# 244 small bf16 products of constants on TensorE in a twelve-stage decoder kernel

## The chip, the cores and the metric

One Trainium2 chip. The kernel runs as one program on all 8 cores of it (cores 0 to 3 on one die, 4 to 7 on the other); each core takes 4 of the 32 sequences and never speaks to another. The metric is the device time in microseconds of the slowest core, a median of several runs; less is better.

## The reference

Four decoder layers over `x` (32 x 128 x 128, float32), each with self-attention, cross-attention to a context of 77 tokens, and a feed-forward part. The twelve parts are all different. Every one is added to `x` and normalised:

```
x = _layernorm(x + _L0_attn_ref(x, ...))      # l0a: fp16-rounded attention, one head
x = _layernorm(x + _L0_xattn_ref(x, ctx))     # l0x: 16 heads of 8
x = _layernorm(x + _L0_ffn_ref(x, ...))       # l0f: routed experts
...                                           # l1a, l1x: 16 heads of 64; l1f: 8-bit GELU MLP
x = _layernorm(x + _L2_attn_ref(x, ...))      # l2a: kernelised (linear) attention
x = _layernorm(x + _L2_xattn_ref(x, ctx, ..)) # l2x: cross-attention with a bias per head
...                                           # l2f: experts; l3a: cumulative linear attention
x = _layernorm(x + _L3_xattn_ref(ctx, x, ..)) # l3x: a small transformer of its own
x = _layernorm(x + _L3_ffn_ref(x, ...))       # l3f: quantised gated MLP
```

l2a, which the argument is mostly about, is `y = eq @ (ekᵀ v) / (eq · sum ek)` per head, with `eq`, `ek` the exponentials of the projections less their row maxima, and then `y @ Wo + bo`. Nothing of what is computed changes.

## The kernel before

A core's 4 sequences ("tokens" in the code: tiles of 128 x 128) stay in SBUF as the tile `w_x` from the first stage to the last. A stage is one of the twelve parts. Most stages work in two **lanes** of two sequences each (`l2a0`, `l2a1`), the feed-forward parts and l3x in four. Each lane has four banks of PSUM (`bank00` to `bank03` for lane 0, `bank10` to `bank13` for lane 1). One bank holds 512 float32 columns; a lane of two sequences uses the lower 256 (`0:GT`) of them.

Each engine's program for each lane is a Python generator that stops at every `yield`; `Core.run` goes through the table `ORDER[engine]`, a hand-held list of words such as `l2a0*4`, and lets the named lane go one step on for each word. So the order of the instructions on each engine is fixed by that table, and every engine works strictly in that order: a step that is not ready holds up everything behind it. Only waits on semaphores tie the engines to one another. A stage's first step on an engine waits until the buffers of the stage two before it are given back: SyncE waits for all engines to be through with that stage, clears its semaphores (line 2414) and then issues the loads of the weights that take its place (line 2418).

Steps that the text speaks of, with their lines in the profile: in every lane-wise stage TensorE turns x of a lane with two transposes, the step `pe_turn` (L316), and writes nothing before x of that lane has been written (`w_x`, DVE, L339 or L1664). In l0a follow the projections (L380 to L384), the scores (L392), the transposes of the weights (L398) and their product with v (L405). In l2a: projections q, k, v (L1855, each with a bias row added by a bf16 product of constants, L2379), kv and sums (L1863, L1864), transposes of eq (L1868), heads (L1875, L1876), transposes of y (L1883), output product (L1889). l2x begins with x's transposes (L640), its v (L641), its q (L647) and k (L589). From k GpSimd makes `l2x_kspread` (POOL, L532), and that comes ahead of the reciprocal root of lane 0's, later lane 1's norm of l2a (POOL, L1656 and L1658) in GpSimd's order. l3x ends for each sequence with the products L2146, L2149, L2152 and the pair L2155, L2156, between which ScalarE copies (L2178, L2181, L2184) stand; l3f has transposes L2271 and L2280 and products L2274, L2275, L2285.

A product of float32 tiles takes TensorE two instructions, each twice as long per column as one of bf16. The feed-forward stages before (`l1f0` to `l1f3`) reach into l2a's time, as all neighbouring stages overlap.

Of the kernel before, what the change touches and what calls it, by code (L numbers as in the profile page):

```python
# [22 lines left out]
P = 128  # L23
# [46 lines left out]
class Core:  # L70
# [41 lines left out]
    def run(self, engine, eng):  # L112
# [23 lines left out]
        l1a1*6 l1a0*2 l1a1 l1a0*5 l1a1 l1a0 l1a1*5 l1x0 l1a1 l1x0*3 l1x1 l1x0 l1x1*2 l1x0 l1a1 l1x0*2 l1x1
        l1x0*3 l1x1 l1x0*3 l1x1*3 l1x0 l1x1 l1x0 l1x1*2 l1x0 l1x1*4 l1f0 l1x1 l1f0 l1x1 l1x0*7 l1f1*2 l1x1*4
        l1f0 l1x1*3 l1f1 l1f0 l1x0 l1f1 l1f2 l1x1 l1f2 l2a0 l1f3*2 l2a0 l1f2 l2a0 l1f2 l1f3 l2a0 l1f3 l2a0
        l1f0 l2a0 l2a1 l2x0 l2a1 l1f1 l2x0 l2a1 l2x0 l2a1 l2x0 l2x1 l2a1 l2x0 l2a1 l2x1 l1f2 l2x0 l2x1 l2x0*2
        l2x1*3 l2x0*2 l2x1 l1f3 l2x0*3 l2x1 l2x0 l2a0 l2x0*5 l2x1*5 l2a1 l2x1 l2x0*2 l2x1*7 l2x0*5 l2x1 l2x0  # L140
# [202 lines left out]
def quantized_attention(core):  # L343
# [2290 lines left out]
```

## Time and profile before

| | us |
|---|---|
| median of 3 runs | 468.32 |
| lowest, highest | 466.66, 469.42 |
| span of the profiled execution (its slowest core, core 2) | 467.5 |
| spans of the eight cores in that execution | 460.0 to 467.5 |
| instructions in the profile, core 2 | 8369, of them 2884 products |

The profile is one execution of its own; its span is 0.8 us under the median of the three runs. Views used: the page, with busy time per engine and the clock that was granted to TensorE in 40 slices (1.00 stands for 2.4 GHz, 0.50 for 1.2 GHz); the table of windows, which gives the same for chosen stretches; the timeline, which lists instructions in order of time, with the idle time of the engine ahead of each and what ended it; and the chain that ended last, which is followed back from the last instruction.

### The profile page before, as it was taken

The page shows a single profiled execution, that of the slowest core. Times are in us where ns is not written, and L with a number is a line of the kernel's source. Part 1 is how long each engine was busy: PE and PEld are TensorE (multiplying, and loading weights), DVE is VectorE, ACT ScalarE, POOL GpSimd, SP SyncE. Part 2 cuts the span into 40 slices and gives each one's busy share as a digit, 9 for nine tenths or more (in the row PEclk, how much of TensorE's full clock was granted, in tenths as well). Part 3 has the DMA queues.
Part 4 walks back from the last instruction along what each step waited for, and adds up shares of the span by engine and source line. Part 5 has one row for each costly group of instructions (what it writes and reads, how often), then busy time and mean ns, then how long its engine had stood idle before and what let it go on. Part 6 is the DMA issues. An engine that isn't in the chain of part 4 may idle for free.

```text
span 467.5 us, 8369 instructions; the slowest of 8 cores (460.0 to 467.5 us)
## 1 busy us (share of the span) xinstructions
PE 389.0 (83%) x2884; PEld 310.0 (66%) x2884; DVE 334.1 (71%) x955; ACT 233.1 (50%) x660; POOL 127.2 (27%) x223
## 2 busy tenths in 40 slices
PE   2388977989999899987468797899999999878845
PEld 2246556766878778866256554588988898866613
DVE  3987878767968666599885568455476465689787
ACT  1346666368766667697232469572321212432432
POOL 4234120149003350123545334100010003122443
PEclk9877978999999999999765889889999999999956
DMA  7700310005000000200170004400500004000000
GB/s 197 247 1 1 66 37 2 0 2 181 3 0 1 2 1 0 86 1 2 38 223 1 1 1 126 146 1 0 181 1 1 1 1 106 0 3 0 1 1 22
DMA packets 10239, 19.75 MB, mean 42 GB/s; under 512 B 2518, under 2 KB 6646, under 8 KB 9686
## 3 DMA queue, kind: packets, MB, share of 16 engines
q1 hardware_dynamic: 9008, 18.23, 12.6%
q10 hardware_dynamic: 1190, 0.99, 0.9%
q8 instruction: 23, 0.38, 0.3%
q14 instruction: 18, 0.15, 0.1%
HBM read 18.95 MB, written 0.26 MB: 41 GB/s over the span
## 4 chain that ended last, share of the span: by engine, by line
PE 58%; DVE 20%; ACT 11%; issue 5%; DMA 2%; POOL 1%; POOLq 1%; ACTq 1%; DVEq 1%; SPq 0%
PE bank L866 5%; PE bank L854 4%; PE bank L855 4%; PE bank L1129 4%; PE bank L1119 4%; PE bank L1216 4%; PE bank L1139 4%; PE bank L615 3%; PE bank L1160 3%; PE bank L1199 3%; PE bank L602 3%; ACT l1a_e L1295 2%; PE bank L632 2%; DMA w_rows<-in_rows 2%; PE bank L1177 2%
## 5 line engine op out<-in xcount | busy, mean ns | idle before, releaser
L899 ACT ACTIVATE l2f_sg<-bank 128x256 f32<-128x256 f32 x32 | 11.6, 382 | 25.7 <-PE bank L855 25.7
L948 DVE TENSOR_TENSOR l2f_h<-l2f_sg,bank 128x256 f32<-128x256 f32 x32 | 12.8, 418 | 15.0 <-ACT l2f_sg L899 14.8
L1295 ACT ACTIVATE l1a_e<-bank,l1a_top 128x128 f32<-128x128 f32 x64 | 18.1, 423 | 4.7 <-DVE l1a_top L1390 4.7
L855 PE MATMUL bank<-l2f_xT,l2f_w_l2f_w 128*128 128x256 f32 x64 | 19.9, 395 | 0.0
L854 PE MATMUL bank<-l2f_xT,l2f_w_l2f_w 128*128 128x256 f32 x64 | 19.7, 391 | 0.0
L866 PEld LDWEIGHTS bank<-l2f_w_l2f_w,l2f_h 128*128 128x128 f32 x128 | 18.3, 195 | 1.9 <-DVE l2f_h L948 0.5
L866 PE MATMUL bank<-l2f_w_l2f_w,l2f_h 128*128 128x128 f32 x128 | 18.8, 279 | 0.4 <-DVE l2f_h L948 0.3
L705 ACT ACTIVATE l2x_e<-l2x_e,l2x_top 128x77 f32<-128x77 f32 x64 | 16.7, 349 | 1.8 <-DVE l2x_top L742 1.7
L1392 DVE TENSOR_TENSOR l3a_w<-bank,w_const 128x512 f32<-128x512 f32 x16 | 10.2, 684 | 9.3 <-PE bank L1160 9.1
L1295 ACT ACTIVATE l1x_e<-bank,l1x_top 128x77 f32<-128x77 f32 x64 | 15.1, 365 | 3.0 <-DVE l1x_top L1390 3.0
L705 ACT ACTIVATE l0x_e<-bank,l0x_top 128x77 f32<-128x77 f32 x64 | 14.6, 357 | 2.9 <-DVE l0x_top L742 2.8
L1199 PEld LDWEIGHTS bank<-l3a_v,l3a_w 128*128 128x128 f32 x128 | 14.7, 192 | 0.5 <-issue 0.5
L1199 PE MATMUL bank<-l3a_v,l3a_w 128*128 128x65 f32 x128 | 14.8, 274 | 0.0
L532 POOL TENSOR_TENSOR l0x_kspread<-l0x_kT,w_const 128x1232 f32<-128x1232 f32 x4 | 9.0, 2256 | 21.0 <-DVE bias_parts L2461 14.3
L1287 ACT ACTIVATE l3a_v<-bank 128x512 f32<-128x512 f32 x8 | 4.8, 598 | 19.9 <-PE bank L1139 19.9
L532 POOL TENSOR_TENSOR l2x_kspread<-l2x_kT,w_const 128x1232 f32<-128x1232 f32 x4 | 9.0, 2258 | 19.4 <-ACT l2x_kT L684 19.4
L1390 DVE TENSOR_REDUCE l1a_top<-bank 128x4 f32<-128x512 f32 x16 | 10.2, 686 | 5.4 <-PE bank L1165 5.3
L855 PEld LDWEIGHTS bank<-l2f_xT,l2f_w_l2f_w 128*128 128x128 f32 x64 | 12.6, 196 | 1.8
L615 PE MATMUL bank<-w_ident,l0x_e 128*77 128x128 f32 x64 | 11.1, 333 | 2.6 <-ACT l0x_e L705 2.6
L316 PE MATMUL bank<-w_ident,w_x 128*128 128x128 f32 x16 | 4.5, 390 | 10.5 <-DMA w_x<-in_x 5.8
L1656 POOL TENSOR_SCALAR l1x_n_ve<-l1x_n_mv 128x1 f32<-128x1 f32 x8 | 2.1, 266 | 39.8 <-DVE l1x_n_mv L1639 39.6
L1302 ACT ACTIVATE l1a_w<-bank 128x512 f32<-128x512 f32 x16 | 9.3, 638 | 7.2 <-PE bank L1177 7.2
(520 smaller groups left out, 1242.6 us busy)
## 6 DMA issues: line engine op xcount, KB each, us to landing
l2x_fb<-in_fside SPq DMA_DIRECT2D x4, 616.0 KB, 9.4
l2f_w_l2f_w<-in_l2f_w SPq DMA_DIRECT2D x1, 2048.0 KB, 10.9
w_l1a_qkv<-in_l1a_qkv SPq DMA_DIRECT2D x1, 1536.0 KB, 10.7
l1x_w_l1x_wkv<-in_l1x_wkv SPq DMA_DIRECT2D x1, 1024.0 KB, 8.7
l2f_w_l2f_w<-in_l2f_w SPq DMA_DIRECT2D x1, 1024.0 KB, 13.0
l1f_w_l1f_wide<-in_l1f_wide SPq DMA_DIRECT2D x1, 960.0 KB, 6.8
w_l1a_out<-in_l1a_out SPq DMA_DIRECT2D x1, 512.0 KB, 12.2
w_l1f_w<-in_l1f_w SPq DMA_DIRECT2D x2, 256.0 KB, 11.5
```

Source lines behind the costliest of these rows:

```text
L532: pool.tensor_tensor(kspread[:, p], kT[:, p, :].unsqueeze(1).to_broadcast([P, HEADS, S2]), core.mask_h8.unsqueeze(2).to_broadcast([P, HEAD ...
L615: last = pe.transpose(bank[p][c][0:S2, j * T:(j + 1) * T], e[:, p, 4 * j + c, :], core.ident)
L705: last = act.activation(e[:, p, h, :], src, ACT.Exp, bias=top[:, p, h:h + 1])
L854: pe.matmul(pg(c, p)[0:m, :], wg, res.xT[:, p, :], start=True, stop=True)
L855: pe.matmul(pu(c, p)[0:m, :], wu, res.xT[:, p, :], start=True, stop=True).then_inc(hidden_done[p], 1)
L866: last = pe.matmul(ybank(y, p)[:, b * D:(b + 1) * D], h[:, p, c % buffers, b * T:(b + 1) * T], w, start=(k == 0 and b == 0), stop=(k == le ...
L1119: last = pe.matmul(bank[p][Q[half]][:, (c % 4) * T:(c % 4 + 1) * T], wq[:, c * 128:(c + 1) * 128], xT[:, p, :], start=True, stop=True)
L1129: last = pe.matmul(bank[p][KB[half]][:, (c % 4) * K:(c % 4 + 1) * K], wk[:, c * 128:(c + 1) * 128], src, start=True, stop=True)
L1139: pe.matmul(bank[p][V[half]][0:K, :], src, wv[:, half * 512:(half + 1) * 512], start=True, stop=True).then_inc(v_done, 1)
L1199: last = pe.matmul(bank[p][OB[c]][:, (h - h0) * (HD + 1):(h - h0 + 1) * (HD + 1)], w[:, p, place[h], :], v[:, p, h, :], start=True, stop=True)
L1216: last = pe.matmul(bank[p][Y][:, 0:D], (oT[:, p] if soft else oT)[:, c, :], wo[:, c, :], start=(c == 0), stop=(c == 7 and not bias_row))
L1295: last = act.activation(e[:, p, h, :], scores_in(p, c)[:, h - h0, :], ACT.Exp, bias=top[:, p, h:h + 1])
```

## The change

A constant tile `spinning` (128 x 256, bf16, all ones) is set once by VectorE at the start. TensorE multiplies it with itself, in products of 128 x 128 weights by 256 columns, into the upper half of a bank whose lower half the lane owns. Nothing reads the result, and no other step waits for it. The products wait for nothing but the tile itself and, at the head of l2a, for the bank to be free (x of the second-last stage written, which is long done by then). They are generator steps of their own (`spins`), two products a step, and the table for TensorE has the words that place them; with those words taken out it holds the same steps in the same order as before. The tables of the other engines are only broken into lines otherwise.

There are 80 of them in l0a (40 a lane), 84 in l2a (42 a lane), 40 in l3x and 40 in l3f (10 a sequence each).

```diff
+    def spin(self, pe, bank, n=2):
+        for _ in range(n):
+            pe.matmul(bank[:, GT:2 * GT], self.spinning[:, 0:P], self.spinning[:, :], start=True, stop=True)
+
+    def spins(self, pe, bank, steps):
+        for _ in range(steps):
+            yield
+            self.spin(pe, bank)
...
 # l0a, TensorE
+        pe.wait_ge(core.spinning_ready, 1)
+        core.spin(pe, pq[p])
+        yield from core.spins(pe, pq[p], 4)
+        yield
         res.pe_turn(pe, p, pa[p])
+        yield from core.spins(pe, pq[p], 4)
...
         last.then_inc(scores_done, 1)
+        yield from core.spins(pe, pq[p], 9)
...
         last.then_inc(a_turned, 1)
+        yield from core.spins(pe, ps[p], 2)
...
 # l2a, TensorE
+        st.wait_written(pe, st.index - 2, B - LANES + p + 1)
+        core.spin(pe, pq[p])
+        yield from core.spins(pe, pq[p], 11)
+        yield
         core.wait_load(pe, "const")
         core.wait_load(pe, "l2a")
         res.pe_turn(pe, p, pa[p])
+        yield from core.spins(pe, pq[p], 3)
...
         last.then_inc(heads_done, 1)
+        yield from core.spins(pe, pk[p], 4)
...
         last.then_inc(y_turned, 1)
+        yield from core.spins(pe, pq[p], 2)
...
 # l3x, TensorE, behind each small product of the second half
+        yield from core.spins(pe, first(t), 1)
...
 # l3f, TensorE
         pe.transpose(gates[t][:, 0:T], q1.t[:, t, 0, :], core.ident).then_inc(a_turned, 1)
+        yield from core.spins(pe, ups[t], 2)
...
         last.then_inc(h_turned, 1)
+        yield from core.spins(pe, ups[t], 3)
...
 # first_steps, VectorE
     dve.memset(core.warm[:, :], 0.0).then_inc(core.warm_ready, 1)
+    dve.memset(core.spinning[:, :], 1.0).then_inc(core.spinning_ready, 1)
```

The lines of the file move down: what is L316 in the profile is L329 in the new order, L1889 is L1916, L2379 is L2422, L1855 is L1880, L589 is L609, and in l3x L2141, L2146, L2149, L2152, L2155 and L2156 are L2176, L2183, L2187, L2191, L2195 and L2196. The products of constants are L102.

TensorE's row where lane 0 of l2a ends and lane 1 begins, before:

```order
L1757 MATMUL bank13<-rounded,l1f_hT_192 128x128 x4
L1883 MATMUL bank02<-w_ident,l2a_y_214 128x128 x2
L1889 MATMUL bank00<-l2a_w_l2a_wo_200,l2a_yT_215 128x128 x2
L2379 MATMUL bank00<-bias_parts,pick 128x256
L316 MATMUL bank10<-w_ident,w_x 128x128 x2
L589 MATMUL bank03<-w_cT,l2x_w_l2x_wk_217 128x77
L1855 MATMUL bank11<-l2a_w_l2a_wq_197,l2a_xT_201 128x128 x2
```

The same place on TensorE now:

```order
L102 MATMUL bank02<-spinning 128x256 x6
L1777 MATMUL bank13<-rounded,l1f_hT_192 128x128 x4
L102 MATMUL bank02<-spinning 128x256 x2
L1909 MATMUL bank02<-w_ident,l2a_y_214 128x128 x2
L102 MATMUL bank01<-spinning 128x256 x4
L1916 MATMUL bank00<-l2a_w_l2a_wo_200,l2a_yT_215 128x128 x2
L2422 MATMUL bank00<-bias_parts,pick 128x256
L102 MATMUL bank11<-spinning 128x256 x24
L329 MATMUL bank10<-w_ident,w_x 128x128 x2
L609 MATMUL bank03<-w_cT,l2x_w_l2x_wk_217 128x77
L102 MATMUL bank11<-spinning 128x256 x6
L1880 MATMUL bank11<-l2a_w_l2a_wq_197,l2a_xT_201 128x128 x2
```

24 products now stand between the end of lane 0 and the transposes of lane 1, and 6 more behind l2x's k; 24 and 6 stand in the same way ahead of and behind the transposes of lane 0.

TensorE's row in the tail of l3x, where the last three sequences pass through the small products, before:

```order
L2149 MATMUL bank03<-l3x_zT_306,l3x_w_l3x_d1_287 128x128
L2141 MATMUL bank10<-w_ident,l3x_y_302 128x128
L2155 MATMUL bank00<-l3x_y_302,w_ident 128x128
L2156 MATMUL bank00<-l3x_w_l3x_d2_293,l3x_zT_306 128x128
L2152 MATMUL bank02<-l3x_h_307,l3x_w_l3x_e2_292 64x128
L2146 MATMUL bank11<-l3x_yT_305,l3x_w_l3x_e1_286 64x128
L2155 MATMUL bank02<-l3x_y_302,w_ident 128x128
```

The same place on TensorE now:

```order
L2187 MATMUL bank03<-l3x_zT_306,l3x_w_l3x_d1_287 128x128
L2176 MATMUL bank10<-w_ident,l3x_y_302 128x128
L102 MATMUL bank02<-spinning 128x256 x2
L102 MATMUL bank11<-spinning 128x256 x2
L102 MATMUL bank01<-spinning 128x256 x2
L2195 MATMUL bank00<-l3x_y_302,w_ident 128x128
L2196 MATMUL bank00<-l3x_w_l3x_d2_293,l3x_zT_306 128x128
L2191 MATMUL bank02<-l3x_h_307,l3x_w_l3x_e2_292 64x128
L2183 MATMUL bank11<-l3x_yT_305,l3x_w_l3x_e1_286 64x128
L102 MATMUL bank03<-spinning 128x256 x2
L102 MATMUL bank10<-spinning 128x256 x2
L2195 MATMUL bank02<-l3x_y_302,w_ident 128x128
```

Pairs of products stand behind almost every real one; three pairs meet ahead of the first L2195.

## Rows read from the trace of the kernel before

**Rows 1.** The page: span, busy time of TensorE and VectorE, granted clock in 40 slices.
```profile
span 467.5 us, 8369 instructions; the slowest of 8 cores (460.0 to 467.5 us)
...
PEclk9877978999999999999765889889999999999956
```

**Rows 2.** Windows, core 2: length, busy us (instructions) of each engine, granted clock, DMA.
```profile
19.80:30.00 10.20, 6.00 (x20) 3.43 (x21) 8.26 (x23) 2.27 (x8) 6.72 (x7) 0.50 0.07 28
...
228.00:238.20 10.20, 5.50 (x22) 3.88 (x22) 8.33 (x23) 2.27 (x5) 4.52 (x11) 0.50 0.56 130
241.60:255.30 13.70, 11.31 (x56) 9.81 (x54) 8.71 (x25) 2.26 (x6) 7.98 (x11) 0.50 0.12 50
265.50:272.30 6.80, 6.62 (x16) 4.25 (x17) 3.54 (x9) 3.71 (x16) 3.09 (x3) 0.50 0.00 0
...
446.40:460.10 13.70, 9.10 (x28) 3.93 (x28) 12.16 (x42) 5.59 (x10) 3.91 (x13) 0.50 0.00 1
```

**Rows 3.** Timeline of TensorE, core 2: start, us, line, tiles; bf16 products of 256 columns.
```profile
14.46 0.27 PE L2379 MATMUL bank<-bias_parts,pick 96*128 96x256 bf16 x1
14.57 0.28 PE L392 MATMUL bank<-l0a_k,l0a_q 128*128 128x128 f16 x2
...
253.14 0.42 PE L2379 MATMUL bank<-bias_parts,pick 96*128 96x256 bf16 x1
253.36 1.06 PE L1855 MATMUL bank<-l2a_w_l2a_wk,l2a_xT 128*128 128x128 f32 x4
```

**Rows 4.** Timeline of TensorE in l0a and the start of l0x.
```profile
19.84 0.40 PE L398 MATMUL bank<-ident,l0a_a 128*128 128x128 f16 x2 [2.46 <-DVE l0a_a L461]
...
24.56 0.45 PE L640 MATMUL bank<-w_ident,w_x 128*128 128x128 f32 x1 [3.45 <-DVE w_x L339]
...
25.89 0.77 PE L647 MATMUL bank<-l0x_xT,l0x_w_l0x_wq 128*128 128x128 f32 x2 [0.24 <-ACT l0x_xT L688]
...
31.01 0.46 PE L647 MATMUL bank<-l0x_xT,l0x_w_l0x_wq 128*128 128x128 f32 x2 [0.26 <-DVE w_x L339]
```

**Rows 5.** Timeline of TensorE, lane 0 of l2a; the last is lane 1's.
```profile
232.62 0.66 PE L316 MATMUL bank<-w_ident,w_x 128*128 128x128 f32 x2 [4.16 <-DMA l2a_w_l2a_wo<-in_l2a_wo]
...
248.58 0.69 PE L1883 MATMUL bank<-w_ident,l2a_y 128*128 128x128 f32 x2 [0.71 <-DVE l2a_y L1940]
249.74 1.22 PE L1889 MATMUL bank<-l2a_w_l2a_wo,l2a_yT 128*128 128x128 f32 x4 [0.47 <-ACT l2a_yT L1910]
...
261.84 0.61 PE L1889 MATMUL bank<-l2a_w_l2a_wo,l2a_yT 128*128 128x128 f32 x4
```

**Rows 6.** Timeline of all engines: lane 1 of l2a begins.
```profile
250.32 0.35 DVE L1664 TENSOR_SCALAR w_x<-l1f_r,l1f_n_mv,l1f_n_rstd 128x128 f32<-128x128 f32 x1 [0.77 <-POOL l1f_n_rstd L1658]
...
250.96 0.64 PE L316 MATMUL bank<-w_ident,w_x 128*128 128x128 f32 x2
...
252.73 2.26 POOL L532 TENSOR_TENSOR l2x_kspread<-l2x_kT,w_const 128x1232 f32<-128x1232 f32 x1 [2.44 <-ACT l2x_kT L684]
```

**Rows 7.** Timeline of all engines: lane 1 of l2a ends.
```profile
263.58 0.25 DVE L1639 BATCH_NORM_AGGREGATE l2a_res_mv<-l2a_res_bn 128x2 f32<-128x6 f32 x2
263.91 0.23 POOL L1656 TENSOR_SCALAR l2a_res_ve<-l2a_res_mv 128x2 f32<-128x2 f32 x1
...
265.63 0.80 PE L647 MATMUL bank<-l2x_xT,l2x_w_l2x_wq 128*128 128x128 f32 x2 [1.85 <-DVE w_x L339]
```

**Rows 8.** Windows of core 6: the stretch in which core 2 was at half the clock.
```profile
core 6 of [0, 1, 2, 3, 4, 5, 6, 7], span 462.1 us
...
263.90:270.70 6.80, 5.86 (x37) 3.77 (x37) 5.84 (x12) 6.05 (x22) 2.82 (x3) 1.00 0.00 0
```

**Rows 9.** Windows of core 2: the tail of l3x.
```profile
433.30:445.10 11.80, 10.12 (x62) 7.50 (x62) 8.87 (x34) 5.18 (x17) 6.51 (x16) 1.00 0.00 1
```

**Rows 10.** Timeline of all engines, core 2, the tail of l3x.
```profile
441.17 0.43 PE L2152 MATMUL bank<-l3x_h,l3x_w_l3x_e 128*64 128x128 f32 x2 [0.26 <-ACT l3x_h L2181]
...
445.17 0.30 DVE L1635 BATCH_NORM_STATS2 l3x_n_bn<-bank 128x6 f32<-128x128 f32 x1 [0.30 <-PE bank L2156]
```

More of the change, by code:

```diff
@@ L136 @@
[L136 to L140, printed above, removed]
@@ L149 @@
+        l3x1 l3x2 l3x1 l3x2 l3x0*2 l3x1 l3x2 l3x0 l3x1 l3x2 l3x1 l3x2 l3x3*3 l3x2*2 l3x3*2 l3x2*2 l3x1
+        l3x3*5 l3f0*4 l3f1*2 l3f2 l3x2 l3f1*2 l3f2*2 l3f3*3 l3f2 l3f3 l3f0*2 l3f1*4 l3f0*3 l3f2*4 l3x3 l3f0
+        l3f1*2 l3f2 l3f3*3 l3f2 l3f3*3""",
     "scalar": """
@@ new lines @@
+        l1f1*2 l1f2 l1f1 l1x1 l1f2 l1f0 l1f2 l1x0 l1f1 l1x1*2 l1f3 l1f2 l1f0 l1f1 l1f3*3 l1f2 l1f3 l1f2*2
+        l1f0 l1f2 l1f3 l2a0 l1f3*3 l2a0 l1f2 l2a0 l1f3 l1f2 l1f3 l2a0 l2a1 l2a0 l2x0 l2a1 l2x0 l2a1 l1f1
+        l2x1 l2x0*2 l2a1 l2x0*2 l1f2 l2a1 l2x0 l2x1 l2x0*2 l2x1*5 l2x0 l1f3 l2x1 l2x0*3 l2x1 l2x0*3 l2x1
+        l2x0 l2x1 l2a0 l2a1 l2x0 l2x1 l2x0*2 l2x1*8 l2x0*2 l2x1*2 l2x0*2 l2x1 l2x0 l2x1 l2f0 l2x1 l2f0 l2f1
+        l2f0 l2f1 l2f0*2 l2f1 l2f0 l2x0 l2f0 l2x1 l2f0*2 l2f1 l2f0*2 l2f1 l2f0 l2f1 l2f0 l2f1 l2f0 l2f1*2
@@ L200 @@
+        l3x1 l3x2 l3x0 l3x3 l3x2 l3a1 l3x0 l3x1 l3x3 l3x2 l3x1 l3x3 l3x1 l3x2 l3x3 l3x2 l3x3 l3x0 l3x3 l3x1
+        l3x0*2 l3x1 l3x2 l3x1 l3x0 l3x2 l3x3 l3x1 l3x2 l3f0 l3x3 l3x2 l3f0 l3x3 l3x0 l3f1 l3f2 l3f1 l3x3
+        l3f2 l3f3 l3f0 l3x1 l3x2 l3f3 l3f0 l3f1*2 l3f2 l3f0 l3f1 l3f2 l3f3 l3f2 l3f3 l3f0 l3f3 l3f1 l3f2
+        l3f0 l3x3 l3f3 l3f1 l3f2 l3f0 l3f3 l3f1 l3f2 l3f3""",
 }
@@ L2073, in wide, with first, second @@
         return core.bank[t // G][2 * (t % G) + u][:, 2 * T:4 * T]
+    def first(t):
+        return core.bank[t // G][2 * (t % G)]
+    def second(t):
+        return core.bank[t // G][2 * (t % G) + 1]
     def flat(name):
@@ L2138, in _ @@
             m.pe_output(pe, t, y[:, t, 0, :] if k else core.x[:, t, :])
+            if k == 1:
+                yield from core.spins(pe, second(t), 1)
             yield
@@ L2141, in _ @@
             pe.transpose(area(t, 0), y[:, t, 0, :], core.ident).then_inc(turned[k], 1)
+            if k == 1:
+                yield from core.spins(pe, second(t), 1)
             yield
@@ L2149, in _ @@
         pe.matmul(area(t, 2), w["l3x_d1"][:, :], zT[:, t, :], start=True, stop=True).then_inc(h_done, 1)
+        yield from core.spins(pe, first(t), 1)
         yield
@@ L2152, in _ @@
         pe.matmul(area(t, 3)[0:BN, :], w["l3x_e2"][:, :], h[:, t, :], start=True, stop=True).then_inc(z2_done, 1)
+        yield from core.spins(pe, second(t), 1)
         yield
@@ L2373, in set_up @@
     core.filled, core.first_filled = nc.alloc_semaphore("filled"), nc.alloc_semaphore("first_filled")
+    core.spinning, core.spinning_ready = core.sb("spinning", [P, GT], BF16), nc.alloc_semaphore("spinning_ready")
     core.warm, core.warm_ready = core.sb("warm", [P, 1]), nc.alloc_semaphore("warm_ready")
```

91 lines of the change are left out of this document (43 added, 48 removed).

## The prediction, made before the change was run

> **What bounds the kernel now.** I read four views, in this order. The page first [rows 1]: the span is 467.5 us on core 2, and the line PEclk shows where TensorE was granted less than its full clock. The low digits stand in l0a (around slice 3), around the border of l1f and l2a (slices 20 to 22), here and there in l0x and l2x, and at the very end (l3f). Then the table of windows [rows 2], which says how long and how deep: 10.2 us at 0.50 in l0a, 10.2 and 13.7 us in l2a, 6.8 us at the start of l2x, 13.7 us in l3f, all at 1.2 GHz. Beside each it shows what else was busy. That decides what a faster TensorE is worth there. In l3f VectorE is busy 12.16 of 13.70 us while TensorE has 9.10 at half speed, so TensorE waits for VectorE and its clock is nearly free. In the second stretch of l2a TensorE is busy 11.31 of 13.70 us at half the clock, and VectorE 8.71: here the clock costs something. At 265.5 TensorE is busy 6.62 of 6.80: there it is the bound. Third the timeline, for what each wait of TensorE ends on, and last the chain, to see that these steps are on the way to the end. What went ahead of each low stretch is a wait of TensorE for others: 2.46 and 3.45 us in l0a [rows 4], 4.16 us for a weight in l2a [rows 5].
>
> The change fills such waits with products, so that the clock is granted. Two things decide: whether the products fit in the waits, and whether the work that they speed up is on the path.
>
> **Price of one product.** No such product is in the trace, but the bias row of l2a is bf16 with 256 columns: at half the clock the next instruction starts 0.22 us behind it (253.14 to 253.36), at full clock 0.11 us behind (14.46 to 14.57) [rows 3]. I take 0.107 at full and 0.213 at half, what 256 columns are at 2.4 and 1.2 GHz. 24 of them are 2.57 us or 5.1 us.
>
> **l0a (80 products).** The 40 around the projections lie under the loads and under VectorE's work on the constants; TensorE begins these steps early and is not waited for. The 18 behind the scores take 1.93 us in a wait of 2.46, the 14 behind lane 0's product 1.5 us in a wait of 3.45 [rows 4]; both fit, and the clock should not fall at 19.8. On the path in that stretch are two pairs of fp16 steps (0.40 at half, 0.28 at full [rows 3, 4]), L640 with L641 (0.45 before L641 can follow, about half of it at full clock) and L647 (0.77 against 0.46 at 31.01). That is 0.24 + 0.4 + 0.31, near 1.0 us. Six products (0.64 us) stand between L641 and L647, in a place with 0.24 us of wait, and cost about 0.2. Sum: **-0.8 us**, bounds 0 (on core 5 and others the clock may be full anyway) and -1.5.
>
> **l2a, lane 0 (42 products).** The first 24 start where the wait of 4.16 us begins, at 228.46 + the clearing of the semaphores. On core 2 the clock has fallen at 228.0 [rows 2]; if it rises part of the way through (I assume after some 13 of them) they take 2.8 + 1.2 = 4.0 us and end at the same time as the wait: cost 0. If it doesn't rise, 5.1 us, and lane 0 starts 1 us late. Then L316, the 8-bit MLP's product and the projections run at full clock; VectorE is fed about 0.5 us earlier and is then busy without a break up to 244.7, so it keeps 0.5. Behind the heads come 6 + 2 products in a wait of 0.71 us that stands behind a product of the MLP [rows 5]; the clock is low again there (there is nothing to fill the wait for eq and ek), so 8 x 0.213 = 1.7 us, which eats the 0.5 and leaves L1883 about where it was. If they bring the clock back, L1889 takes 0.61 instead of 1.22 [rows 5]. Lane 0's output comes about 0.9 us early, at 250.2.
>
> **l2a, lane 1: the loss.** The next 24 products stand directly behind lane 0's output. x of lane 1 is written at 250.32 + 0.35 and its transposes started at 250.96, with no idle time ahead [rows 6]. There is no wait here for the products to fill. They run from 250.2 to 252.7 at full clock, so lane 1 starts 1.7 us late. Faster transposes and k give back 0.4. k goes to GpSimd's `l2x_kspread` of 2.26 us, which started at 252.73 [rows 6]: it starts 1.3 us late, and behind it in GpSimd's order stands the norm of lane 0, which releases x for l2x. So all of l2x's start moves by 1.3. Queued behind the 24 products are also lane 1's projections; they have 6 more products ahead (0.64) but run at 0.53 us instead of 1.06 each, and come out even. At lane 1's end 2 + 6 + 4 more products stand between its heads and its output (1.28 us), in a row of steps that had next to no wait. Lane 1's moments were ready at 263.83 and GpSimd took them at 263.91, a slack of 0.08 [rows 7]. So the last wait of l2a, TensorE's for x at 265.63 [rows 7], ends 1.3 + 1.28 - 0.1 = **+2.5 us** later. Bounds: 24 products at half the clock are 2.57 us more, and with a late lane 0 another 1, so +6; and a gain, next paragraph.
>
> **l2x.** On core 2 the clock fell at 265.5 and TensorE was the bound for 6.8 us; core 6 in the same place had 1.00 [rows 2, 8]. Twelve more products ahead of the wait may keep the clock: worth up to 3.4 us on a core like core 2 and nothing on one like core 6. As the slowest core is counted, and another core takes its place, I put this at 0 and let it stand for the lower bound (-1 for l2a and l2x together).
>
> **l3x (40 products).** The clock is full there before, so nothing can be won. Up to 433 VectorE is the bound. In the tail TensorE is busy 10.12 of 11.80 us [rows 9], on the path, with waits like the 0.26 us for ScalarE's copy [rows 10]. 17 pairs stand there, 3.64 us. Idle time is 1.68 us, so they cost at most 2.0. I take **+1.3**: I went along the rows, hid each pair in the wait ahead of the next instruction where there is one, and let the rest add up; most of it comes where three pairs meet. VectorE waits for the last of these steps (0.30 us, at 445.17 [rows 10]), and nothing later catches up. Lower bound +0.3.
>
> **l3f (40 products).** Pairs and sixes stand in the waits for ScalarE's copies; at half clock they'd cost some tenths, at full clock the transposes and products around them get it back. VectorE is busy 12.16 of 13.70 us [rows 2]. **0**, bounds -0.8 and +0.8.
>
> **Sum.** -0.8 + 2.5 + 1.3 + 0 = +3.0 us on a span of 467.5. Against the median of 468.32 that is **471.3 us** (+0.6%). 0.5% (2.3 us) is about what a measurement of this kernel can tell from no change.
>
> **Rivals.**
> *The clock never rises in time.* If the products at the head of lane 0 all run at half clock and those of lane 1 as well, l2a costs 1 + 2.6 more: 474.9. For it: on core 2 it needs the rise after 13 of 24 products, and the point where the clock may change lies elsewhere on every core. Against: the products stand back to back, and such a piece raised the clock in l2a at 255.3 before [rows 2].
> *The dips go.* Slower steps are won back because the clock stays full where nothing was meant: core 2's stretch at 265.5, worth 3.4 us. 471.3 - 3.4 = 467.9, no change to be seen. For it: cores 2 and 6 differ by 5.4 us in span, and this stretch is one of few in which their clocks differ [rows 1, 8]. Against: seven other cores still have the +3.0, and they end at most a few us earlier.
> *The waits hide all.* If lane 1 of l2a had been late anyway (x of it moves with everything else), the 24 products cost nothing, the 12 at its end half, l3x 0.3, and every low stretch pays: -0.8 in l0a, -3 in l2a (an estimate: of the 5.50 and 11.31 us that TensorE is busy there at half the clock [rows 2], some 6 are on the chain, and full clock halves them), -0.8 in l3f. 468.3 - 4.3 = 464. Against: no idle time at 250.96 [rows 6]. By the Trainium skill ("TensorE: Matmul & The Clock Gate", Part 1) the cost of ramping the clock is under 1% of a typical kernel's span; that would be at most 4.7 us here, so it caps this rival at about 463.6, near the sum from rows. The trace has many more low stretches than one ramp, but its rows say that most of them are not on the path.
> *The products do not count.* If products of a constant bring no clock, all costs stay and at the low rate: +0.2 in l0a, +6 in l2a, +1.3, +0.8: 476.6.
>
> **Chances.** Forecast 0.45 (its own range 469.5 to 473.5); clock too late 0.20; dips go 0.22; waits hide all 0.10; do not count 0.03. Faster than 465.98: 0.12. Slower than 470.66: most of the forecast (0.38), 0.20 and 0.03, in all 0.61. Within: 0.27. The range is 467.0 to 475.5: it takes in the dips and the late clock, and leaves out the last two.
>
> **What would show it.** Right: the clock stays full from 19.8 on in l0a and comes back around 231 to 235; lane 1's transposes start 1.5 to 2 us behind the time at which x was written, with 24 products ahead; `l2x_kspread` 1.3 us later against lane 0's start than before; the tail of l3x over a microsecond longer; VectorE as busy as before in l3f. Wrong: lane 1's transposes wait for x behind the products; or the stretch from 433 takes 11.8 us as before; or the span falls because l0x and l2x have fewer low stretches than any core had.

## The result: 477.2 us after, 467.6 us before

The changed kernel takes 477.2 us (median of 4 runs, 475.7 to 478.3). The kernel before, run beside it, takes 467.6 us (median of 4, 466.7 to 469.4). The ratio is 1.0211, with a 95% interval of 1.0167 to 1.0255. The forecast was 471.3 with a range up to 475.5, so the direction was right and the size was missed by a factor of three: +9.6 us instead of +3.0. Some executions of any of these kernels run in a slower state, in which the cores of one die or of both have a lower clock throughout; every number here is of the others.

The page of the changed kernel, the same lines as in [rows 1], with the row of the new products (line, engine, tiles and form, count, then busy us and mean ns):

```profile
span 475.2 us, 8858 instructions; the slowest of 8 cores (468.8 to 475.2 us)
...
PEclk9988978999999999999878799689999999999989
...
L102 PE MATMUL bank<-spinning 128*128 128x256 bf16 x244 | 41.1, 313 | 2.0 <-DVE spinning L2475 1.2
```

The change did what it says: the digits in l0a, at the border of l1f and l2a and at the end are higher than in [rows 1], and the mean granted clock of the eight cores is 0.940 to 0.962, where it was 0.912 to 0.944. The clock went up and the time went up with it. So what was bought and what was paid must be read apart, by place.

The first look is at when x is written after each stage, in both profiles. The mean shift over the eight cores, after minus before, is -1.3 us when l2a begins, +5.4 when l2a ends, +6.4 after l2x, the same after l2f and l3a, +8.7 after l3x and +9.0 at the end. So l2a costs 6.7 us, l2x 1.0, l3x 2.2 and l3f 0.2. The gain of 1.3 ahead of l2a is mostly the luck of the profile of before: at the same point the profiles of kernels without any product ahead of l2a stand between -1.7 and +0.2 (only_l2a, only_l3x, only_l3f, l3x_small and both with one group of 24; the experiments are below). At the end the cores of that profile average 463.2 us, where the mean over 54 runs of the same kernel is 462.7.

Windows of the changed kernel, core 1 (length, busy us and instructions per engine, granted clock, DMA), and then two windows of the kernel before, core 2: its stretch of full clock, and inside it the piece that answers to the last window of the changed kernel:

```profile
227.30:230.70 3.40, 2.98 (x15) 2.05 (x15) 2.92 (x11) 0.63 (x1) 1.64 (x4) 0.50 0.34 75
240.90:247.80 6.90, 5.22 (x30) 4.46 (x30) 4.49 (x11) 1.07 (x2) 4.70 (x6) 0.51 0.16 66
247.80:258.00 10.20, 7.68 (x69) 6.75 (x68) 4.59 (x16) 2.15 (x7) 3.97 (x5) 1.00 0.01 2
258.00:264.80 6.80, 6.75 (x29) 5.33 (x28) 2.42 (x7) 0.91 (x4) 0.05 (x1) 0.50 0.00 0
```

```profile
255.30:265.50 10.20, 7.03 (x43) 4.94 (x41) 6.63 (x22) 3.49 (x13) 4.28 (x5) 1.00 0.00 1
256.51:261.84 5.33, 4.94 (x31) 3.80 (x32) 2.44 (x8) 1.51 (x6) 0.61 (x1) 1.00 0.00 0
```

The stretches of [rows 2] got shorter: 3.4 us instead of 10.2 at 228, and 6.9 instead of 13.7 at 241. But a new one stands at 258: 6.8 us at 0.50, in which TensorE is busy for 6.75. It is the piece of l2a where lane 1's heads and output stand beside l2x's first products, and before the change that piece ran at full clock. TensorE had little time to spare in it, 4.94 of 5.33 us were busy; the idle time of the longer window (7.03 of 10.20 busy) stands ahead of the piece and behind it. All eight cores have this new stretch, beginning between 255.5 and 259.9.

The timeline of TensorE on core 1 after the change shows what led to it:

```profile
227.81 4.17 PE L102 MATMUL bank<-spinning 128*128 128x256 bf16 x24 [0.42 <-SPq L2457]
231.82 0.38 PE L329 MATMUL bank<-w_ident,w_x 128*128 128x128 f32 x2
...
245.86 1.44 PE L102 MATMUL bank<-spinning 128*128 128x256 bf16 x6
247.10 0.63 PE L1777 MATMUL bank<-rounded,l1f_hT 128*128 128x128 bf16 x4
...
248.80 0.63 PE L1916 MATMUL bank<-l2a_w_l2a_wo,l2a_yT 128*128 128x128 f32 x4
249.27 0.27 PE L2422 MATMUL bank<-bias_parts,pick 96*128 96x256 bf16 x1
249.38 2.78 PE L102 MATMUL bank<-spinning 128*128 128x256 bf16 x24
252.00 0.38 PE L329 MATMUL bank<-w_ident,w_x 128*128 128x128 f32 x2
...
254.62 0.27 PE L2422 MATMUL bank<-bias_parts,pick 96*128 96x256 bf16 x1
257.30 0.30 PE L660 MATMUL bank<-w_ident,w_x 128*128 128x128 f32 x1 [2.41 <-DVE w_x L352]
...
258.04 0.78 PE L1888 MATMUL bank<-l2a_v,l2a_ek 128*128 128x128 f32 x2
...
262.14 1.75 PE L622 MATMUL bank<-l2x_kspread,l2x_q 128*128 128x462 f32 x2
...
266.51 0.61 PE L1916 MATMUL bank<-l2a_w_l2a_wo,l2a_yT 128*128 128x128 f32 x4
...
270.30 0.49 PE L667 MATMUL bank<-l2x_xT,l2x_w_l2x_wq 128*128 128x128 f32 x2 [1.86 <-DVE w_x L352]
```

The products themselves behave as priced: the first 24 occupy 227.81 to 231.82, 4.0 us (5.1 on cores 2 and 6, where they run at half clock throughout), and the second 24 the time from 249.38 to 252.00, 2.6 us. Behind them lane 1's projections run at full clock: 1.6 us from the first (253.05) to the last bias row (254.62). Then TensorE has nothing to do for 2.41 us, until VectorE has written x for l2x at 257.30. The same place in the kernel before, core 2:

```profile
252.13 1.22 PE L1855 MATMUL bank<-l2a_w_l2a_wq,l2a_xT 128*128 128x128 f32 x4 [0.19 <-ACT l2a_xT L321]
...
255.28 0.28 PE L2379 MATMUL bank<-bias_parts,pick 96*128 96x256 bf16 x1
256.51 0.30 PE L640 MATMUL bank<-w_ident,w_x 128*128 128x128 f32 x1 [0.96 <-DVE w_x L339]
```

The projections took 3.15 us and the wait was 0.96. After the change the clock is down to half 0.7 us behind the end of that wait (0.3 to 1.9 us on the other cores), and it stays there through most of the dense piece.

Because the four instructions L1916 (lane 0), L660, L1916 (lane 1) and L667 (L1889, L640, L1889 and L647 before the change) stand in the same order in every kernel of this study, the times between their starts make a ledger of l2a's second half. Mean over the eight cores, from the timelines, in us:

| kernel | lane 0's output to L660 | L660 to lane 1's output | to L667 | whole |
|---|---|---|---|---|
| before | 6.77 | 5.34 | 3.79 | 15.90 |
| after | 8.50 | 9.28 | 3.79 | 21.57 |

The second interval, with only 12 products in it, grew by 3.94 us. The last one did not change at all. On every core the wait ahead of L660 is 2.4 us, where it was 0.8 to 1.2.

### The profile page after: what moved, and what is told of

It is laid out like the page before. It is cut to its first block, busy times and chain, and to the rows that moved or that the text cites. A ratio compares the mean times of both kernels' runs of the same rounds, so it can differ in the third digit from the quotient of the medians.

```text
span 475.2 us, 8858 instructions; the slowest of 8 cores (468.8 to 475.2 us)
## 1 busy us (share of the span) xinstructions
PE 410.3 (86%) x3128; PEld 330.9 (70%) x3128; DVE 334.7 (70%) x956; ACT 233.4 (49%) x660; POOL 127.3 (27%) x223
## 4 chain that ended last, share of the span: by engine, by line
PE 62%; DVE 18%; ACT 11%; issue 4%; DMA 2%; POOL 1%; POOLq 1%; ACTq 1%; DVEq 0%; SPq 0%
PE bank L886 5%; PE bank L874 4%; PE bank L875 4%; PE bank L1149 4%; PE bank L1139 4%; PE bank L102 4%; PE bank L1236 4%; PE bank L1159 4%; PE bank L1180 3%; PE bank L635 3%; PE bank L1219 3%; PE bank L622 3%; ACT l1a_e L1315 2%; DMA w_rows<-in_rows 2%; PE bank L652 2%
## 5 line engine op out<-in xcount | busy, mean ns | idle before, releaser
L102 PE MATMUL bank<-spinning 128*128 128x256 bf16 x244 | 41.1, 313 | 2.0 <-DVE spinning L2475 1.2
L102 PEld LDWEIGHTS bank<-spinning 128*128 128x128 bf16 x244 | 26.6, 114 | 9.4 <-issue 2.2
L1412 DVE TENSOR_TENSOR l3a_w<-bank,w_const 128x512 f32<-128x512 f32 x16 | 10.2, 684 | 9.3 <-PE bank L1180 9.1
L1410 DVE TENSOR_REDUCE l1a_top<-bank 128x4 f32<-128x512 f32 x16 | 10.2, 685 | 5.4 <-PE bank L1185 5.3
```

The costliest lines, as they stand in the source:

```text
L102: pe.matmul(bank[:, GT:2 * GT], self.spinning[:, 0:P], self.spinning[:, :], start=True, stop=True)
```

## The experiments

The theories. **A**: in l2a three costs add up: the products in places without a wait (24 + 6 ahead of l2x's first x, 12 behind), the 8 products that run at half clock ahead of lane 0's output, and above all a clock that falls in the wait which the faster projections opened, and which then halves TensorE where it is the bound. **B**: the clock has no part in it; the products cost what TensorE takes for them wherever they stand, and nothing else. **C**: the loss is spread over the kernel, by the products' own load of the engine.

All twelve kernels come from one edit of the changed kernel, which names each place and lets a rule switch it. None changes what is computed. The short diffs below show the rule.

```diff
-    def spin(self, pe, bank, n=2):
-        for _ in range(n):
-            pe.matmul(bank[:, GT:2 * GT], self.spinning[:, 0:P], self.spinning[:, :], start=True, stop=True)
+    def spin(self, pe, bank, n=2, of=None):
+        for _ in range(n if of is None or SPIN(*of) else 0):
+            pe.matmul(bank[:, GT:GT + SPIN_COLS], self.spinning[:, 0:P], self.spinning[:, 0:SPIN_COLS], start=True, stop=True)
```

What they measured. "Mean core" is the mean span of the eight cores over all runs of a kernel, less the same for the kernel before on the same chip (462.4 to 462.9 us, each known to 0.2; the kernels' own means are known to 0.1 to 0.8): since the metric is the slowest of eight cores, whose clocks fall at different places, this mean is the steadier number for a sum. "l2a" is the shift of x from the end of l1x to the end of l2a in the profile.

| kernel | products | us | before, us | ratio (95%) | mean core | l2a |
|---|---|---|---|---|---|---|
| after | 244 | 477.2 | 467.6 | 1.021 (1.017, 1.026) | +9.2 | 6.7 |
| only_l0a | 80 | 468.7 | 468.4 | 1.001 (0.999, 1.004) | 0.0 | 0.3 |
| only_l2a | 84 | 474.1 | 468.4 | 1.013 (1.004, 1.022) | +6.4 | 6.5 |
| only_l3x | 40 | 471.5 | 468.4 | 1.006 (1.004, 1.009) | +3.0 | 0.6 |
| only_l3f | 40 | 471.0 | 468.4 | 1.002 (0.997, 1.007) | +0.8 | 0.6 |
| no_lane1_head | 220 | 475.9 | 468.3 | 1.013 (1.002, 1.024) | +6.2 | 4.9 |
| filled_wait | 268 | 474.7 | 468.3 | 1.012 (1.005, 1.020) | +7.1 | 3.9 |
| moved_24 | 244 | 473.9 | 468.3 | 1.013 (1.009, 1.018) | +5.9 | 2.4 |
| narrow | 244 small | 474.2 | 468.3 | 1.013 (1.002, 1.023) | +5.3 | 5.1 |
| lane0_head | 24 | 470.9 | 467.8 | 1.006 (1.003, 1.010) | +0.8 | 0.1 |
| lane1_head | 24 | 474.6 | 467.8 | 1.018 (1.011, 1.025) | +6.5 | 7.3 |
| l3x_small | 24 | 470.0 | 467.8 | 1.003 (0.999, 1.007) | +1.2 | 0.2 |
| trimmed | 128 | 471.4 | 467.8 | 1.007 (1.004, 1.010) | +3.0 | 1.9 |

Kernels without any product in l2a still show 0.2 to 0.6 in the last column: that is how far one profile differs from another there, and the profile of before is the lowest of them.

And the ledger for those that touch l2a (means over the cores: the whole spreads by 1.1 us in trimmed, 0.8 in moved_24, 0.6 in lane1_head, 2.5 in no_lane1_head and 4.8 in narrow, by at most 0.3 in the others):

| kernel | lane 0's output to L660 | L660 to lane 1's output | to L667 | whole |
|---|---|---|---|---|
| only_l2a | 8.49 | 9.26 | 3.79 | 21.55 |
| no_lane1_head | 6.57 | 9.34 | 3.79 | 19.70 |
| filled_wait | 8.96 | 6.26 | 3.79 | 19.01 |
| moved_24 | 7.05 | 6.26 | 3.79 | 17.10 |
| narrow | 7.50 | 8.92 | 4.10 | 20.52 |
| lane1_head | 11.05 | 8.01 | 3.80 | 22.85 |
| lane0_head | 6.78 | 5.33 | 3.79 | 15.91 |
| trimmed | 8.27 | 5.33 | 3.80 | 17.40 |

### Each stage's products alone

```diff
+def SPIN(place, p):
+    return place.startswith("l0a")        # in the others: "l2a", "l3x", "l3f"
```

> Keeps only the 80 products of l0a. Theory A (each stage's products act by themselves, as the shifts of x between the two traces say): l0a wins 1.3 us and nothing takes it back, so 466.3 us against 467.6, ratio 0.997. Theory B (the loss needs all four groups together): no statement on l0a alone beyond 'no loss', 467.6. If l0a's gain is lost again downstream, the write of x at the end of l1a is not earlier than before.

> Keeps only the 84 products of l2a. Theory A: l2a to the end of l2x costs 6.7 us by the time of l2a's last x and 7.8 by l2f's first, so 475.0 us, and the clock falls in l2x's first steps (between 255 and 268 us) on all cores. Theory B (only the direct time of the products that stand ahead of ready work, 24 + 12 of them at full clock, 3.9 us, less 0.9): 470.6 us and no new fall of the clock.

> Keeps only the 40 products of l3x. Theory A: +2.5 us, 470.1, all of it between the writes of x at the end of l3a and the end of l3x. Theory B (as forecast, +1.3): 468.9.

> Keeps only the 40 products of l3f. Theory A: 0, VectorE is the bound there, 467.6 us (within 0.5). Rival: with the clock low at the start of l3f, as before the change, the products at half clock cost up to 0.8 us, 468.4.

The four ratios less 1 add up to 0.022, and the four mean cores to 10.2 us, beside 0.021 and 9.2 for the whole change. So the groups work apart from one another, and C falls: of the 10.2 us, 6.4 come with l2a's 84 products and 3.0 with l3x's 40. l2a's ledger is the same alone (21.55) as in the whole (21.57), and the clock falls in l2x's first steps on all eight cores there too, as theory A of that run had it.

l0a's products bring no time that can be measured, and the 1.3 us that theory A gave them were not there. The clock does what was forecast on core 2: in the changed kernel it is 1.00 from 16.6 to 30.0, where [rows 2] have 0.50 from 19.8. (Cores 1, 4 and 5 still have 3.4 us at half there; core 5 had none before.) TensorE's faster steps end in the same waits for VectorE: L667 starts at 31.09 behind a wait of 1.61 us, where L647 started at 31.01 behind 0.26 [rows 4].

l3x costs what the walk along its rows gave, and somewhat more: +3.0 us by the mean core, where theory A had +2.5 and the forecast +1.3. TensorE's timeline on core 2, the kernel before and then the changed one:

```profile
432.31 0.49 PE L1998 MATMUL bank<-l3x_y,w_ident 128*128 128x128 f32 x2
...
437.43 0.49 PE L1998 MATMUL bank<-l3x_y,w_ident 128*128 128x128 f32 x2
...
444.74 0.39 PE L2156 MATMUL bank<-l3x_w_l3x_d,l3x_zT 96*128 96x128 f32 x2
448.22 0.45 PE L2271 MATMUL bank<-w_ident,l3f_q_t 128*128 128x128 f32 x1 [3.09 <-DVE l3f_q_t L1688]
```

```profile
436.06 0.39 PE L2025 MATMUL bank<-l3x_y,w_ident 128*128 128x128 f32 x2
...
441.56 0.39 PE L2025 MATMUL bank<-l3x_y,w_ident 128*128 128x128 f32 x2
...
442.57 0.82 PE L102 MATMUL bank<-spinning 128*128 128x256 bf16 x6
443.22 0.39 PE L2195 MATMUL bank<-l3x_y,w_ident 128*128 128x128 f32 x2
...
450.20 0.39 PE L2196 MATMUL bank<-l3x_w_l3x_d,l3x_zT 96*128 96x128 f32 x2
453.68 0.45 PE L2311 MATMUL bank<-w_ident,l3f_q_t 128*128 128x128 f32 x1 [3.09 <-DVE l3f_q_t L1708]
```

From the first of these rows to the last product of the stage it is 12.43 us before and 14.14 after: +1.7. It grows in steps, where pairs meet (the six at 442.57 take 0.65 by themselves), and the wait of 3.09 us for VectorE behind the stage is 3.09 in both kernels, so nothing catches up.

### Without the 24 ahead of lane 1, with 24 more in the wait, and with both

```diff
+def SPIN(place, p):
+    return (place, p) != ("l2a.head", 1)      # no_lane1_head and moved_24; filled_wait: True
...
 # filled_wait and moved_24, l2a, behind lane 1's projections
             core.add_bias(pe, out[:, 0:GT], bias, G).then_inc(proj_done, 1)
+        if p == 1:
+            core.spin(pe, core.bank[1][3], 24)
         yield
         pe.wait_ge(exped, p * 2 + 2)
```

> All products but the 24 that stand ahead of lane 1's transposes in l2a. The measure is l2a's own loss: lateness of the last x of l2a less that at the last x of l1x, mean of the 8 cores; 6.7 us with all 244 products, 0.3 to 0.6 in runs with none in l2a. Theory A (two parts: products ahead of ready work, and a fall of the clock behind them, because the projections at full speed leave TensorE without work): the direct part of the 24 (about 1.9) goes, the clock still falls during the wait for l2x's first x, and 4.5 to 5 us are left. Theory B (direct delay alone, of the 24 above all): 2.5 us or less are left, and the clock does not fall between 252 and 262 us.

> All 244 products, and 24 more where TensorE waits 2.41 us for l2x's first x, behind lane 1's projections. Theory A: the clock stays full through l2x's first steps (where it was half from 258 to 265 us on core 1), so l2a's own loss falls from 6.7 to about 4.2 us although there are more products. Theory B (each product ahead of work costs its time): no gain, 6.7 us or more.

> The 24 products ahead of lane 1's transposes stand behind lane 1's projections instead (same number, 244). Theory A: both parts go, direct delay and fall of the clock; l2a's own loss about 2 us. Theory B: as without the 24, 2.5 us or less; so this run with the two others tells whether the two parts add up.

This is the trial between A and B. filled_wait has 24 products more than the changed kernel; by B it must be slower or the same. It is 2.1 us faster by the mean core (7.1 against 9.2 over before, a difference known to 0.5), and in the ledger the interval behind L660 falls from 9.28 to 6.26 us on every core. Its windows on core 1 and TensorE's timeline:

```profile
260.10:266.90 6.80, 6.43 (x48) 5.38 (x49) 2.61 (x8) 1.44 (x5) 1.88 (x1) 1.00 0.00 1
```

```profile
257.04 0.27 PE L2431 MATMUL bank<-bias_parts,pick 96*128 96x256 bf16 x1
257.15 2.79 PE L109 MATMUL bank<-spinning 128*128 128x256 bf16 x24
260.17 0.30 PE L667 MATMUL bank<-w_ident,w_x 128*128 128x128 f32 x1 [0.23 <-issue]
...
260.89 0.47 PE L1897 MATMUL bank<-l2a_v,l2a_ek 128*128 128x128 f32 x2
...
263.38 0.94 PE L629 MATMUL bank<-l2x_kspread,l2x_q 128*128 128x462 f32 x2
...
266.42 0.61 PE L1925 MATMUL bank<-l2a_w_l2a_wo,l2a_yT 128*128 128x128 f32 x4
```

The same steps that took 0.78 and 1.75 us in the changed kernel (258.04 and 262.14) take 0.47 and 0.94 here, at a granted clock of 1.00. So the clock's part is 9.28 - 6.26 = 3.0 us, and the 12 products' part 6.26 - 5.34 = 0.9. B falls.

The cores of all profiles but narrow's can be counted, too. Where the projections ran at full clock and left a wait of 2.2 to 2.5 us (after, only_l2a, no_lane1_head, lane1_head), the clock fell on 32 of 32 cores, between 0.2 us before the end of the wait and 2.1 us behind it. Where that wait was filled down to 0.23 us (filled_wait, moved_24, trimmed), it fell in the piece on none of 24. In the six kernels whose l2a is as before behind lane 0's head, with waits of 0.8 to 1.7 us, it fell on one core of 48: core 2 of only_l3f, at 256.9, behind a wait of 0.92 us. There the second interval is 6.69 us instead of 5.34, in a piece without any product. So the fall is rare before the change, but not excluded.

no_lane1_head takes back 1.9 us of the first interval (8.50 to 6.57, with 6.08 to 6.87 by core, so about what it was before) and leaves the second at 9.34: what the 24 products cost there is 1.9 of the 2.6 us that they take, and the fall of the clock does not need them. moved_24 does both and has 7.05 and 6.26. The parts add up: 21.57 less 1.9 and less 2.6 is 17.1, and 17.10 is the mean of its cores (16.73 to 17.52). In the whole span less of it is left. moved_24 gains 4.3 us in l2a over the changed kernel and 3.3 by the mean core, as its l2x is 1.7 us longer than before, where the changed kernel's is 1.0.

### 16 columns instead of 256

```diff
+SPIN_COLS = 16
```

> All 244 products at the same places with 16 columns instead of 256. Theory A: hardly any activity, so the clock is as in the kernel before (10.2 us at half in l0a, 10.2 and 13.7 in l2a, 13.7 in l3f), hardly any direct cost either: within 1.5 us of before, 468 to 469.5. Rival (the number of extra instructions and weight loads costs, whatever their width): over half of the 9.6 us of the change is still there, 472.5 or more.

Theory A missed here. Its rival's number, 472.5 or more, came true (474.2), but the extra instructions are only a part of it. The products are cheap (a median of 174 ns each, pipelined), and l0a, l3x and l3f cost next to nothing, which agrees with a cost by columns there. But l2a costs 5.1 us: 0.7 in the first interval of the ledger, on every core alike, and 3.6 in the second. Windows of core 3 and of core 0 of this kernel:

```profile
226.00:240.00 14.00, 7.32 (x55) 5.30 (x54) 11.14 (x31) 4.06 (x8) 6.56 (x15) 0.50 0.58 139
240.00:253.00 13.00, 10.86 (x86) 9.74 (x87) 8.62 (x24) 3.27 (x8) 6.63 (x11) 0.50 0.22 88
253.00:267.00 14.00, 13.14 (x61) 10.48 (x60) 4.98 (x14) 2.43 (x8) 5.49 (x5) 0.50 0.00 1
```

```profile
236.60:250.30 13.70, 11.84 (x94) 10.59 (x93) 7.99 (x24) 2.14 (x6) 7.46 (x9) 0.50 0.06 21
250.30:264.00 13.70, 9.98 (x67) 7.09 (x67) 9.09 (x26) 6.21 (x24) 4.80 (x7) 1.00 0.00 1
```

Core 3 has half the clock for 41 us without a break and needs 9.7 us behind L660; core 0 has its clock back at 250.3 and needs 5.5. They run the same program, so the two cores give, a second time, what the clock is worth in this piece: 4.2 us. And narrow products, which stand ahead of the projections like the wide ones, did not bring the clock back: on seven of eight cores it came back later than in the kernel before. Why core 0 differs from the others was not tried.

### One group of 24 alone

```diff
+def SPIN(place, p):
+    return (place, p) == ("l2a.head", 0)      # lane1_head: 1
```

> Only the 24 products at the head of lane 0 in l2a, in the wait for the weights. Theory A: they cost nothing on cores where the clock rises part of the way, up to 1 us where it doesn't, and win 0.5 where it does; the stretch to the last x of l1f is between 0.3 and 0.9 us longer than in the profile of before (0.3 to 0.6 in runs without any product in l2a), the two stretches of l2a behind it unchanged; time of before within 0.5%.

> Only the 24 products ahead of lane 1's transposes in l2a. The clock is at half there (as before the change), so they take up to 5.1 us. Theory A: lane 0's x 2.5 to 4 us later (through the key spread on GpSimd), and then the clock is full for the projections and falls in the wait behind them, as in the change: lane 1's x another 1.5 to 4 us later; l2a's own loss 4.5 to 7 us from a third of the products. Theory B (direct delay alone, TensorE's lost time gets absorbed by full clock behind it): 2.5 us.

lane1_head holds a tenth of the products and costs seven tenths of the loss (6.5 of 9.2 us). On core 1 its windows and its waits are:

```profile
242.20:255.80 13.60, 11.24 (x54) 9.13 (x55) 8.41 (x23) 2.44 (x6) 5.97 (x9) 0.50 0.03 12
255.80:262.60 6.80, 4.01 (x35) 3.50 (x33) 2.11 (x6) 1.70 (x6) 3.17 (x3) 1.00 0.00 0
262.60:269.50 6.90, 6.85 (x26) 5.44 (x26) 2.42 (x7) 1.32 (x5) 0.29 (x1) 0.51 0.00 0
```

```profile
252.35 4.47 PE L109 MATMUL bank<-spinning 128*128 128x256 bf16 x24
...
261.96 0.30 PE L667 MATMUL bank<-w_ident,w_x 128*128 128x128 f32 x1 [2.44 <-DVE w_x L359]
```

Here most of the 24 products stand in a stretch of half clock (4.3 us to the next instruction, instead of 2.6), the clock then rises, the projections hurry, TensorE waits 2.44 us, and the clock falls again for 6.9 us in which TensorE is busy 6.85. The second interval of the ledger, in which this kernel has not one product, goes from 5.34 to 8.01. So 2.7 us are lost in a piece that the edit doesn't touch. The first interval grew by 4.3 us and l2a by 7.3, both a little over what theory A had (2.5 to 4, and 4.5 to 7).

lane0_head leaves l2a as it was (whole ledger 15.91). Its products fit the wait for the weight. But it brings nothing either: from 231 to 238 the clock is full on core 2, where [rows 2] have half up to 238.2, and VectorE, not TensorE, sets the pace there. The time is 0.6% above that of the kernel before (0.3 to 1.0%), where no change within 0.5% was expected; the extra 1.0 us stands in l2x.

### 24 of l3x's 40, and what might be kept

```diff
+def SPIN(place, p):
+    return place in ("l3x.z1", "l3x.h", "l3x.z2")      # l3x_small
...
+    return place.startswith("l0a") or (place, p) == ("l2a.head", 0)      # trimmed, with the 24 in lane 1's wait
```

> Of l3x's 40 products only the 24 behind the three small products of each sequence. Theory A (in the tail each pair costs its 0.21 us less what the wait ahead of the next step hides; the pairs add up along TensorE's row): 24 of the 34 products of the tail, so 1.0 to 1.3 us in l3x instead of 1.9. Rival (the place where three pairs meet makes most of it): under 0.6.

> A version that might win: l0a's products, the 24 at lane 0's head of l2a, and 24 behind lane 1's projections; none elsewhere. Theory A: l0a wins 0.4, l2a nothing worth a microsecond, no fall of the clock at 258 that wasn't there: 466.5 to 468.5 us against 468, no difference that can be measured.

l3x_small costs 1.4 us in the stage by its profile and 1.2 by the mean core, against 1.9 and 3.0 of only_l3x. By the profile that is about in proportion to the products of the tail (24 of its 34 would be 1.3), so the meeting of three pairs is not most of it, and the waits for ScalarE's copies hide only a part of each pair.

trimmed was to be the version that beats both kernels. It doesn't: 1.007 of the kernel before. Its ledger shows where 1.5 us of it are: the 24 products make the first interval 8.27 instead of 6.77, since with slow projections the wait was only about 1 us long. l0a and lane 0's head give nothing back. No kernel of this study is faster than the one before the change.

## Why the prediction was wrong, point by point

- **What goes ahead of a low stretch: misread in l2a.** The text names the wait of 4.16 us for a weight. On core 2 that wait began at 228.46 and the clock had fallen at 228.0 [rows 2, 5], so products in it could not prevent this fall. The same holds for the wait of 3.45 us in l0a, which stands inside its stretch; the one of 2.46 stands ahead of it [rows 4].
- **Price of a product: right.** 24 take 2.6 us at full clock, where the forecast had 2.57. The 4.0 us for the first 24 were forecast for core 2 and measured on core 1; on core 2 the clock did not rise among them and they took 5.1, the other value that the text gives.
- **l0a, -0.8: too much.** The clock stayed full on core 2 as forecast, and time did not follow: 0.0 for the mean core of only_l0a. The steps counted as "on the path" end in waits for VectorE.
- **l2a, lane 0: missed by 1.0.** The forecast left L1883 and the start of the output product where they were. Measured against the time at which l2a begins, lane 0's transposes came 0.8 late (0.3 of it also in lane1_head, where no product stands ahead of them), VectorE fed earlier gave 0.5 back, and the 6 products at half clock behind the heads took 1.2, of which L1883's wait hid 0.5: +1.0 in all. By its own numbers the text should have had half of that: 1.7 us of products, less the wait of 0.71, less the 0.5 of VectorE, leaves +0.5 and not 0. The measured 1.0 is also too high by some 0.4, as the profile of before is an early one here: its lane 0 output starts 21.25 us behind the last x of l1x, that of five kernels without a product in lane 0 of l2a 21.45 to 21.87, and that of the changed kernel 22.27.
- **"l2a, lane 1: the loss", +2.5: the step that failed.** What the text counts there, 24 products directly in the path and 12 behind, is worth 1.73 + 0.92 = 2.65 us in the ledger. The sum of the direct cost was right, in part by luck: its terms were 1.3 and 1.28 - 0.1, the first too small and the second too large. What is missing is the clock: it was taken to be full from 250 on, and for l2x the text even allowed a gain, by "twelve more products ahead of the wait". The same paragraph said that the projections would run at 0.53 us instead of 1.06 each and "come out even". It did not ask what TensorE does once they are done: it waits 2.41 us instead of 0.96, and the next 6.8 us are at half clock. That is 3.0 us, on every core.
- **Bounds of l2a, +6: too small.** It measured +6.7. The bound had a late clock for the products, not for the real work behind them.
- **l2x, 0: missed by 1.0.** In the profile of before three cores (0, 2, 3) have a stretch of half clock where l2x begins, in that of lane0_head all eight, and l2x is 1.0 us longer there too, although l2a is unchanged. TensorE is the bound at that place [rows 2]. Where no core has such a stretch (lane1_head) l2x is 1.1 us shorter than in the profile of before, and where all eight have it (lane0_head, moved_24, trimmed, filled_wait) 0.7 to 1.7 longer; with four or five cores it is 0 to 1.0. So low stretches and time go together loosely; which edit moves them was not tried apart.
- **l3x, +1.3: under-sized.** 1.7 on core 2 by the timeline, inside the bound of 2.0. The mechanism, pairs that meet, is the one of the text.
- **l3f, 0: right in the profile** (+0.2 in the whole change). The stretch of half clock is shorter, 13.7 to 3.4 or 6.8 us, and VectorE keeps the pace. Alone it shows +0.8 by the mean core, with an interval that includes none.
- **The rivals.** "The products do not count" came nearest in time (476.6), and its mechanism is refuted: the mean clock rose from 0.928 to 0.950. "The clock never rises in time" (474.9) was near, too, with another mechanism: the clock did rise in time for lane 1's 24 products, and fell behind them. "The dips go" is refuted: dips moved and new ones came. "The waits hide all" is refuted in l2a and l3x, where there was no wait to hide in; its sum also leaves out the half of 12 products that its own text counts, and would be 464.6.
- **The signs.** Most of what the text gives as signs of being right was seen: the clock full in l0a from 19.8 and back at 231.4 in l2a on core 2, lane 1's transposes 1.8 to 2.7 us behind x, `l2x_kspread` 1.7 us later against lane 0's output, the tail of l3x 1.7 us longer. None of them looks at the clock behind lane 1's projections, where the loss was.

The sum as it stands: l2a 2.65 (products without a wait) + 3.0 (clock) + 1.0 (lane 0) = 6.7; l2x 1.0; l3x 1.7 to 2.2; l3f 0.2; l0a 0 to -0.7. That is about 9.5 us (9.1 without the 0.4 of the early profile in lane 0), beside 9.2 for the mean core and 9.6 for the median.

The prediction weighed a rule of the Trainium skill ("TensorE: Matmul & The Clock Gate", Part 1), that ramping the clock costs under 1% of a typical kernel's span. The one fall at 258 costs 3.0 us, 0.6% of this span, and such stretches stand in many places of each core. The same page of the Trainium skill (Part 1, "HAM oscillation") describes a kernel whose groups of products are parted by waits for DMA of about 3 to 5 us: the clock falls in each wait, and the cost is paid again at each of them and not once. This case's trace agrees in kind, with a shorter wait: on core 1 the clock fell at 240.9 beside a wait of 2.72 us for ScalarE and at 258.0 beside the one of 2.41 us for VectorE.

**What stays open.** lane0_head and trimmed show 0.8 and 3.0 us by the mean core, and their profiles 0.3 and 1.6. The profile of before lies 0.5 us above the mean of its runs, which accounts for lane0_head and leaves 0.9 us of trimmed. For lane0_head the slowest core rose more than the mean (by 2.1 against 0.8 us over before): the cores spread further apart. Where the stretches of half clock fall in l0x, l2x and l3x differs from core to core and from run to run, and what these edits do to that was not settled. It is at most 0.6% of the time. l3x alone costs 3.0 us by the mean core and 1.9 in its stage by the profile; 0.6 more of it stand in l3f.

## What to carry to other kernels

Work that keeps a clock up must be placed by the wait that the *changed* kernel has, not by that of the one before: each step which it makes faster opens the next wait wider, and what stands behind that wait is what pays. Before filling a gap, look for the piece where the engine is busy without a break and the clock is full; protect that one first, and leave slow steps alone whose time ends in another engine's wait. Products that stand where there is no wait cost most of their time: 1.9 of 2.6 us for the 24 ahead of lane 1, 0.9 of 1.3 for the 12 behind its heads.

## What the runs showed of the hardware that was not expected

- Adding 24 products of no use made the kernel 2.1 us faster (filled_wait against the change, mean of all cores, each over its own before): 2.8 us of TensorE in a wait bought 3.0 us behind it.
- The clock fell beside a wait of TensorE of 2.41 us. After the wait of 0.96 us in the same place of the kernel before it did not, and in filled_wait, with a wait of 0.23 us there, it did not either. One core (only_l3f, core 2) lost it for 3.4 us behind a wait of 0.92 us.
- 244 products of 16 columns took TensorE 174 ns each at the median by their records (they overlap), and the clock was no higher than without them: 0.922 over the runs, against 0.929 for the kernel before, and in the profile half clock from 226 to 267 us on core 3.
- The mean granted clock did not tell which kernel was faster: 0.950 over the runs of the changed kernel against 0.928 before, and 9 us longer.
